# Group sums of GroupNorm statistics on VectorE: 32x32 block transposes and row adds in place of float32 matmuls

## The diff under test

The sums lie in the first columns of tiles of 128x32 that are zero elsewhere. VectorE transposes such a tile in 32x32 blocks, so that 32 channels lie along a row, adds them in eights, writes each group's sum, scaled, eight times along the row, and transposes back. The matmuls with the averages, their PSUM tile and the matrix on GpSimd go away; GpSimd zeroes the two new tiles. The places of `centre` and `variance` in VectorE's list stay as they were.

```diff
+        sums = sb("sums", [P, 32], f32)
+        squares = sb("squares", [P, 32], f32)
...
-        stat = ctx.enter_context(nc.psum_tensor("stat", [P, 512], f32))
...
-            def group_mean(i):
-                wait_all(pe, (sums_ready, 4 * (i + 1)), (gain_ready, i))
-                nc.tensor.matmul(stat[:, 0:CH], group_avg[:, :], sums[:, 0, :], start=True, stop=False)
-                nc.tensor.matmul(stat[:, 0:CH], group_avg[:, :], sums[:, 1, :], start=False,
-                                 stop=True).then_inc(mean_ready, 1)
-
-            def group_var(i):
-                pe.wait_ge(squares_ready, CH * (i + 1))
-                nc.tensor.matmul(stat[:, CH:2 * CH], group_avg[:, :], squares[:, :], start=True,
-                                 stop=True).then_inc(var_ready, 1)
...
                 pair(u, A, 0, first_unit)
-                if h == 1 and stats:
-                    group_var(i + 1)
-                if h == 1 and late:
-                    group_mean(i + 1)
                 pair(u, A, 1)
                 pair(u, B, 0, first_unit)
                 pair(u, B, 1)
-                if h == 1 and late:
-                    group_var(i + 1)
                 inner(u, first_unit)
-                if h == 0 and stats:
-                    group_mean(i + 1)
                 outer(u)
...
+            def group_total(source, n, scale):
+
+                nc.vector.transpose(turned[:, :], source).then_inc(stat_step, 1)
+                dve.wait_ge(stat_step, n + 1)
+                nc.vector.tensor_reduce(octet[:, :], turned[:, :].rearrange("p (g m) -> p g m", m=GROUP), AX.X,
+                                        ALU.add).then_inc(stat_step, 1)
+                dve.wait_ge(stat_step, n + 2)
+                nc.vector.tensor_scalar(spread[:, :].rearrange("p (g m) -> p g m", m=GROUP),
+                                        octet[:, :].unsqueeze(2).broadcast_to([P, 32 // GROUP, GROUP]),
+                                        scale / (GROUP * H * W), None, ALU.mult).then_inc(stat_step, 1)
+                dve.wait_ge(stat_step, n + 3)
+                nc.vector.transpose(total[:, :], spread[:, :]).then_inc(stat_step, 1)
+                dve.wait_ge(stat_step, n + 4)
+
             def centre(i):
-                dve.wait_ge(mean_ready, i + 1)
-                nc.vector.tensor_scalar(negmean[:, :], stat[:, 0:CH], -1.0, None,
-                                        ALU.mult).then_inc(negmean_ready, 1)
+                dve.wait_ge(sums_ready, 4 * (i + 1))
+                group_total(sums[:, :], 8 * i, -1.0)
+                nc.vector.tensor_tensor(negmean[:, :], total[:, 0:CH], total[:, CH:2 * CH],
+                                        ALU.add).then_inc(negmean_ready, 1)
...
             def variance(i):
-                wait_all(dve, (var_ready, i + 1), (norm_ready, 2 * i))
-                nc.vector.tensor_scalar(gn[:, 0, :], stat[:, CH:2 * CH], GN_EPS, None,
+                wait_all(dve, (squares_ready, CH * (i + 1)), (norm_ready, 2 * i))
+                group_total(squares[:, :], 8 * i + 4, 1.0)
+                nc.vector.tensor_scalar(gn[:, 0, :], total[:, 0:CH], GN_EPS, None,
                                         ALU.add).then_inc(variance_ready, 1)
```

More of the change, by code:

```diff
@@ L63, in groupnorm_conv3x3_residual @@
         ident = sb("ident", [P, P], f32)
-        group_avg = sb("group_avg", [P, P], f32)
         zrow = sb("zrow", [P, CH, W], f32)
-        sums = sb("sums", [P, 2, CH], f32)
-        squares = sb("squares", [P, CH], f32)
+        sums = sb("sums", [P, 32], f32)
+        squares = sb("squares", [P, 32], f32)
+        turned = sb("turned", [P, 32], f32)
+        octet = sb("octet", [P, 32 // GROUP], f32)
+        spread = sb("spread", [P, 32], f32)
+        total = sb("total", [P, 32], f32)
         negmean = sb("negmean", [P, CH], f32)
@@ L105, in groupnorm_conv3x3_residual @@
         sums_ready = sem("sums_ready")
-        mean_ready = sem("mean_ready")
+        stat_step = sem("stat_step")
         negmean_ready = sem("negmean_ready")
         squares_ready = sem("squares_ready")
-        var_ready = sem("var_ready")
         variance_ready = sem("variance_ready")
@@ L185, in _ @@
             pool.memset(ident[:, :], 0.0).then_inc(const_step, 1)
-            pool.memset(group_avg[:, :], 1.0 / (GROUP * H * W)).then_inc(const_step, 1)
             pool.memset(zrow[:, :, :], 0.0)
@@ L190, in _ @@
             pool.memset(edges[:, :, W + 1:W + 2], 0.0)
-            pool.wait_ge(const_step, 2)
+            pool.memset(sums[:, :], 0.0)
+            pool.memset(squares[:, :], 0.0)
+            pool.wait_ge(const_step, 1)
             pool.affine_select(out=ident[:, :], in_=ident[:, :], compare_op=ALU.not_equal, fill=1.0,
[L193 to L202, removed]
+                               base=0, pattern=[[-1, P]], channel_multiplier=1).then_inc(const_ready, 1)
             for n in range(8 * IMAGES):
@@ L217, in add_up @@
                                      xbuf[:, par, h, c, :], ACT.Copy,
-                                     accum_out=sums[:, h, c:c + 1]).then_inc(sums_ready, 1)
+                                     accum_out=sums[:, CH * h + c:CH * h + c + 1]).then_inc(sums_ready, 1)
             def square_up(i, par, c):
@@ L492, in _ @@
                 ins.then_inc(w_turned, 1)
-            group_mean(0)
-            group_var(0)
             pe.wait_ge(wt_ready, 9)
```

## The program it belongs to

```python
def _gn(v, G=32, eps=1e-5):
    B_, C_, H_, W_ = v.shape
    g = v.reshape(B_, G, C_ // G, H_, W_)
    m = jnp.mean(g, axis=(2, 3, 4), keepdims=True)
    s = jnp.var(g, axis=(2, 3, 4), keepdims=True)
    return ((g - m) / jnp.sqrt(s + eps)).reshape(v.shape)
...
x = x + _L0_conv_ref(_gn(x), L0_conv_weight)   # weight (256, 256, 3, 3)
```

## Baseline

| | |
|---|---|
| time, median of 3 runs | 2782.88 us (2782.01 to 2784.04) |
| profiled execution | 2782.81 us, span 2781.1 us |
| PE (TensorE matmuls) busy | 2695.7 us, 97% |
| DVE (VectorE) busy | 2497.6 us, 90% |
| ACT (ScalarE) busy | 2128.3 us, 77% |
| chain that ended last | PE 95%, DVE 2%, ACT 1%, DMA 1%, issue 1% |

### One profiled run, no edit

The page is one execution under the profiler, slowest core; times in us unless marked ns, Lnnn a source line. Parts: engine busy times, 40 slices in busy tenths (PEclk is TensorE's granted clock), DMA queues, the critical chain, the costliest instruction groups (busy, mean ns, idle before and its releaser), DMA issues.

```text
span 2781.1 us, 40741 instructions
## 1 busy us (share of the span) xinstructions
PE 2695.7 (97%) x15588; PEld 1531.3 (55%) x15588; DVE 2497.6 (90%) x2347; ACT 2128.3 (77%) x1868; POOL 219.3 (8%) x268
## 2 busy tenths in 40 slices
PE   3879999999999999999999999999999999999998
PEld 1435555555555555555555555555555555555555
DVE  7768999999999999999999999999999999999996
ACT  6658778778778778778778778778787778787773
POOL 0000000000000000000000000000000000000000
PEclk7989999999999999999999999999999999999999
DMA  3646666666666666666666676676676676675653
GB/s 111 165 94 166 119 166 167 120 166 163 123 166 162 124 166 158 127 167 157 127 168 155 128 170 152 130 171 149 132 173 145 134 173 141 138 173 139 140 113 91
DMA packets 74038, 405.32 MB, mean 146 GB/s; under 512 B 8224, under 2 KB 8224, under 8 KB 40992
## 3 DMA queue, kind: packets, MB, share of 16 engines
q0 software_dynamic: 36864, 134.23, 36.0%
q1 hardware_dynamic: 37152, 270.81, 27.3%
HBM read 136.58 MB, written 134.22 MB: 97 GB/s over the span
## 4 chain that ended last, share of the span: by engine, by line
PE 95%; DVE 2%; ACT 1%; DMA 1%; issue 1%; DVEq 0%; SPq 0%; ACTq 0%
PE prod L407 70%; PE prod L420 24%; DVE diff L560 0%; DMA v_lo<-item 0%; ACT xn L223 0%; DMA xbuf<-in_L_conv_weight_dram 0%; ACT xn L239 0%; PE stat L450 0%; DVE item L547 0%; ACT extra L216 0%; ACT v_lo L257 0%; PE stat L449 0%; DVE xbuf L626 0%; DVE item L551 0%; ACT v_hi L261 0%
## 5 line engine op out<-in xcount | busy, mean ns | idle before, releaser
L407 PE MATMUL prod<-v_hi,u_hi 128*128 128x504 f16 (+1 forms) x3072 | 1169.3, 381 | 41.7 <-DMA v_lo<-item 21.7
L407 PE MATMUL prod<-v_lo,u_hi 128*128 128x504 f16 (+1 forms) x3072 | 1169.0, 381 | 0.0
L407 PE MATMUL prod<-v_hi,u_lo 128*128 128x504 f16 (+1 forms) x3072 | 1168.8, 380 | 0.0
L257 ACT ACTIVATE v_lo<-item 128x2048 f16<-128x2048 f32 x256 | 488.6, 1909 | 430.7 <-DVE item L554 309.5
L420 PE MATMUL prod<-v_hi,ue_hi 128*128 128x256 f16 x2048 | 558.9, 273 | 3.9 <-ACT first L280 1.9
L420 PE MATMUL prod<-v_lo,ue_hi 128*128 128x256 f16 x2048 | 559.0, 273 | 0.0
L420 PE MATMUL prod<-v_hi,ue_lo 128*128 128x256 f16 x2048 | 559.0, 273 | 0.0
L407 PEld LDWEIGHTS prod<-v_hi,u_hi 128*128 128x128 f16 x3072 | 303.9, 99 | 396.4 <-issue 24.8
L407 PEld LDWEIGHTS prod<-v_hi,u_lo 128*128 128x128 f16 x3072 | 301.3, 98 | 365.1 <-issue 3.6
L407 PEld LDWEIGHTS prod<-v_lo,u_hi 128*128 128x128 f16 x3072 | 301.2, 98 | 354.2 <-issue 2.8
L261 ACT ACTIVATE v_hi<-item 128x2048 f16<-128x2048 f32 x256 | 486.5, 1900 | 0.0
(11 more groups left out here) (89 smaller groups left out, 2311.0 us busy)
## 6 DMA issues: line engine op xcount, KB each, us to landing
xbuf<-in_x_dram SPq DMA_DIRECT2D x128, 1024.0 KB, 7.6
v_lo<-item POOLq DMA_DIRECT2D x256, 512.0 KB, 5.8
out_dram<-xbuf SPq DMA_DIRECT2D x128, 1024.0 KB, 4.6
xbuf<-in_L_conv_weight_dram SPq DMA_DIRECT2D x2, 1152.0 KB, 6.4
```

The lines of the kernel that those rows point to most:

```text
L257: nc.scalar.activation(v_lo[:, k, :], item[:, k % 2, :], ACT.Copy, scale=-1.0).then_inc(nhi_ready, 1)
L407: ins = nc.tensor.matmul(bank[:, :, o0:o1], w[:, 2 * k + b, col:col + P], v[:, ci, :, b, o0 + kw - 1:o1 + kw - 1], start=(n == 0), stop=(n ...
```

## Measured

The kernel now needs 1.2% more time.

The changed kernel takes 2815.7 us (2815.45 to 2816.09, 4 runs) against 2782.77 us before. The ratio is 1.0118 with a 95% interval of 1.0103 to 1.0133: it is slower by 1.2%, 32.9 us. The profiled execution has a span of 2814.3 us.

What follows compares the result with a forecast made beforehand. TensorE, busy all 83.70 us of an image, was taken as the bound. 2782.9 - 15 (statistics matmuls) - 8.5 (first image) + 1.5 (start) = 2760.9 us; predicted 2761 us, range 2755 to 2769.

Steps and rivals of the forecast that it cites:

- TensorE's share: Taking the statistics matmuls off TensorE saves 15 us over 30 images and 8.5 us in the first image.
- the statistics matmuls: Steady state on TensorE: 0.46 us per image in the chain, taken as 0.5 us, 15 us over 30 images.
- the first image: TensorE's idle, statistics matmuls and slow clock there go, 9.5 us, of which 8.5 us was expected to pass through.
- The clock: First image: after 5.6 us idle TensorE runs at clock 0.50 for about 6 us; about 3 us would return.
- The size of the addition: Four small VectorE instructions per group sum, 0.20 us apart: centre and variance each grow by about 0.8 us.
- The dear transpose: Four added per image; at 2.5 us each VectorE bounds with 88.1 us per image, about 2905 us; slower overall: chance 0.03.
- At the start of the program: VectorE and ScalarE are the chain there; both group sums together delay the first convolution matmul by 1.5 us.
- VectorE has 83.70 - 76.76 = 6.9 us free per image, and 1.6 us more fits: Steady state: VectorE's time per image outside its busy time was taken as room for both longer group sums.

## Afterwards

### Why the prediction was wrong

**The main cause of the outcome.** The change puts 1.89 us per image of small dependent instructions into VectorE's list at two places where VectorE has no wait to absorb them, inside a ring of waits between VectorE and ScalarE that was already nearly as long as TensorE's work. An image went from 83.70 us (TensorE without a gap) to 85.01 us in the mean (the ring), 37.8 us over 29 images; the prediction expected about 83.2 us. Some 26 us of this are the added instructions themselves (84.60 us in the images without a turn of VectorE's loop, 0.90 us more than before). Some 12 us come with the 14 turns of the loop, at which VectorE waits only in kernels with the longer list. With the matmuls away but one VectorE instruction in place of each group sum the kernel took 2761.0 us; the changed kernel takes 2815.7 us.

**TensorE's share: right.** The prediction took 0.5 us per image for the statistics matmuls and 8.5 us for the first image, 23.5 us in all. With this part of the change alone an image took 83.20 us, 0.50 less, and the whole kernel gained 22.1 us. There the second image's first matmul came 8.7 us earlier (166.96 for 175.67 us). The clock was told rightly too: before, TensorE stood 5.6 us and then had a granted clock of 0.50 (1.2 GHz) for 6 us; after the change TensorE is busy throughout the same stretch and its clock shows 1.00.

```profile
107.00:138.00 31.00, 31.00 (x146) 14.07 (x145) 20.29 (x25) 26.05 (x22) 1.72 (x2) 1.00 0.61 170
```

**The size of the addition: nearly right.** Forecast 0.8 us for each of the two group sums, measured 0.93 and 0.96. The dear transpose that was named as the way to slower did not come: it took 0.20 to 0.21 us. The Trainium skill, "VectorE: DVE Perf Modes", section "The three transpose paths", gives 311 ns for blocks of 32x32 in a 128x128 bfloat16 tile; this tile, 128x32 float32, is smaller, and no run here has the page's size. At the start of the program, where 1.5 us were forecast, the first convolution matmul came 0.7 us later (54.79 for 54.04 us); that is no more than two executions with the same start differ by (54.04 and 54.74 us). What the prediction put at nothing is the first image's own chain: the two group sums for the second image stand in it. From the first convolution matmul to the second image's first one it took 115.0 us, and 112.8 us with the group sums left out, so 2.2 us of the first image's gain were lost.

**The step that failed: "VectorE has 83.70 - 76.76 = 6.9 us free per image, and 1.6 us more fits."** The subtraction is right and the conclusion isn't. The idle time of the kernel before was made of named waits: per image 2.87 us for a copy by ScalarE, 1.75 us for TensorE, 0.51 us for ScalarE's normalised rows, 0.44 and 0.37 us of others, and about 1 us of small gaps. Those for TensorE and for the normalised rows:

```profile
1407.01 0.75 DVE L592 SCALAR_TENSOR_TENSOR sumdiff<-prod,unsc,first 128x512 f32<-128x512 f32 x1 [1.75 <-PE prod L407]
1413.39 2.36 DVE L547 SCALAR_TENSOR_TENSOR item<-xn 128x1024 f32<-128x1024 f32 x2 [0.51 <-ACT xn L243]
```

An addition ahead of a wait is free only if what ends the wait doesn't move with it. Here it moved: the group sums stand ahead of rows that ScalarE waits for, and VectorE then waits for what ScalarE does with them. In the changed kernel VectorE still idles 5.35 us in waits in an image of 84.60 us (3.09 + 1.50 + 0.76), all for ScalarE. The real slack can be estimated afterwards: the ring takes 84.60 us with 1.89 us added, so about 82.7 us without, which left some 1.0 us of 83.70 rather than 6.9. Of the 54.8 us between the forecast 2760.9 us and the measured 2815.7 us, this step accounts for all but some 3 us: over 29 images 37.8 us were lost where 14.5 us were to be gained.

Three variants and a control show this. The same instructions without any use, added to the kernel before at the same places, cost 40.7 us, even though mean and variance were on time. Moved directly ahead of the 2.87 us wait, behind the rows that ScalarE needs, they cost nothing (2783.5 us). And the changed kernel with only ScalarE's copy set ahead of the negation that waits for VectorE took 2775.6 us, 40.1 us less, while the same swap did nothing to the kernel before (2782.8 us).

The Trainium skill, "Perfetto Trace Analysis", section "Identifying the Most-Contended Engine", says to find the bottleneck engine by occupancy, and for Vector and Scalar takes this as a fair measure of how near they are to their limit. Here that misleads: VectorE showed 90% in both kernels, and in the swapped one, which is faster, 92%. The Trainium skill, "Perfetto Trace Analysis", section "Optimization Strategy", says to find what the gaps of an engine wait for, and that is what finds the loop.

**What was left over.** 13 us of the 14.6 us between the swapped kernel and the one without group sums lie in the steady state (83.66 against 83.20 us per image); which of its remaining waits closes the ring there was not tested. Besides waits for ScalarE it has waits of VectorE for the DMA that completes the low parts, 7.9 us in all from image 2 on, which the changed kernel has not.

### What to carry to other kernels

Idle time of an engine isn't slack. Before work is moved to an engine off the chain, list its waits, and ask of each what ends it and what that needs from this engine. A wait absorbs an addition that stands between the last hand-over the other engine needs and the wait; an addition ahead of that hand-over moves the end of the wait with it. When a full engine hides a ring of two others, work out the ring's length as well: if it is within the size of the addition, place the new instructions in front of an existing wait, or shorten the ring first by putting the copy that someone waits for ahead of the one that itself waits.

### What the runs showed of the hardware that was not expected

- Dependent small VectorE instructions start 0.22 to 0.25 us apart in the group sum, though they last 0.16 to 0.21 us. So a sum over groups of eight partitions costs about 0.95 us for 32 columns. Those over 128x2 in the kernel before stood 0.20 us apart, so a sixteenth of the columns saves little. The Trainium skill, "VectorE: DVE Perf Modes", section "Rules for kernel authors", advises to minimise the number of chained operations; the trace agrees, with 0.22 to 0.25 us for each further one here.
- Float32 statistics matmuls of two columns cost a full TensorE 0.50 us per image for three products: an image took 83.70 us with them and 83.20 us without.
- The turn of VectorE's loop (every second image) shows in the changed kernel as a wait of 0.6 to 0.9 us ahead of the first instruction of the image, 14 times, 10.4 us in all. That is most of the difference between the images of 84.60 and of 85.44 us in the mean.

```profile
1366.64 1.26 DVE L563 SCALAR_TENSOR_TENSOR diff<-diff 128x1056 f32<-128x1056 f32 x1 [0.66 <-issue]
DVE diff L563 <- issue: 10.4, 14, 0.9
```

  The kernel before has no such wait. The traffic of the instruction queue goes with it, first before, then after:

```profile
q14 instruction: 10, 0.08, 0.0%
q14 instruction: 80, 0.66, 0.1%
```

  All four kernels with the group sums' instructions in VectorE's loop have 80 or 81 of these packets and the 14 waits; the three without have 10 packets and no such wait. So the longer list itself seems to cost code loading at the turn; no run changes the length of the list alone. Where TensorE bounds, the waits cost nothing: the run with the eight instructions ahead of the 2.87 us wait has them and took 2783.5 us.
